# A recurrent attention layer: PSUM banks redistributed, and the attention placed behind the key copies

### What does this kernel compute?

```python
def step(carry, seg):            # q, k, v: [B, H, 64, 64] of one segment
    mem, z = carry
    sq = elu(q) + 1.0
    sk = elu(k) + 1.0
    z = z + sk.sum(axis=-2, keepdims=True)
    scores = einsum('bhsd,bhtd->bhst', q, k) * scale
    att_dot = einsum('bhst,bhtv->bhsv', softmax(scores), v)
    att_mem = einsum('bhsd,bhdv->bhsv', sq, mem) / einsum('bhsd,bhdv->bhsv', sq, z)
    mem = mem + einsum('bhsd,bhsv->bhdv', sk, v)
    att = gate * att_mem + (1.0 - gate) * att_dot
    y = att.reshape(B, SEG, H * DV) @ Wout.T
    return (mem, z), y
```

### Which lines change?

The turned keys move from bank 0 to bank 3, the turned attention from bank 6 to bank 0, the spread gate from bank 1 to bank 6, and the K fills from bank 3 to bank 1, which they share with the V fills; the Q fills stay in bank 0. The waits follow the banks: the K fill waits for VectorE's copy of the V fill before, the Q fill for the placement of the attention two segments back, the V fill for the copy of the K fill, the turning of the keys for the score differences, the gate for the memory values before, and the turning of the attention for the copy of the Q fill. ScalarE calls `place_att(m - 2)` behind the copy of the K fill instead of at the start of the segment.

```diff
@@ -1236,7 +1236,8 @@
         FILLS_OF = [fill for f in range(FILLS) for fill in ((K, f), (Q, f), (V, f))]
         A_SEGMENT = len(FILLS_OF) // NSEG
         FIRST_BANKS = (0, 1, 3, 4, 5)
-        LATER_BANKS = (3, 0, 1)
+        LATER_BANKS = (1, 0, 1)
+        K_TURNED, ATT_TURNED = 3, 0
 
         def chunked(r):
 
@@ -1329,8 +1330,6 @@
                         pe.wait_ge(a.prob_t_done, m)
                     if n == 0:
                         pe.wait_ge(a.kept_act, 2 * FILLS * (b + 1))
-                    if m and (m - 1) // NSEG < BATCH - 1:
-                        pe.wait_ge(a.kept_act, kept_by_act((m - 1) // NSEG + 1, A_SEGMENT * ((m - 1) % NSEG)))
                     for j in range(PAIRS):
                         for g, h in QUARTERS:
                             mm = pe.matmul(bank[2 + g][HALVES[h ^ g], j * DK:(j + 1) * DK], q_t[HALVES[h], b % 2, n, 2 * j + g, :],
@@ -1344,23 +1343,22 @@
                     mm.then_inc(done, 1)
 
                 def turn_k(m):
+                    pe.wait_ge(a.sdiff_done, m + 1)
                     if m:
                         pe.wait_ge(a.sk_done, m)
-                        pe.wait_ge(a.kept_act, kept_by_act((m - 1) // NSEG + 1, A_SEGMENT * ((m - 1) % NSEG) + 1)
-                                   if m - 1 < SEGMENTS - NSEG else 16 * BATCH)
-                    turn(k_t, m, 0, a.k_turned)
+                    turn(k_t, m, K_TURNED, a.k_turned)
 
                 def spread_gate(m):
 
                     pe.wait_ge(a.diag_done, rows_so_far(m))
-                    pe.wait_ge(a.kept_dve, min(FILLS + m + 1, FILLS * BATCH))
-                    pe.matmul(bank[1], half_ones[:], diag_gz[:].rearrange("p g v -> p (g v)"),
+                    if rows_so_far(m) > 1:
+                        pe.wait_ge(a.att_mem_done, rows_so_far(m) - 1)
+                    pe.matmul(bank[6], half_ones[:], diag_gz[:].rearrange("p g v -> p (g v)"),
                               start=True, stop=True).then_inc(a.gb_done, 1)
 
                 def memory_rows(m):
                     pe.wait_ge(a.sq_done, rows_so_far(m))
                     pe.wait_ge(a.mem_g_done, rows_so_far(m))
-                    pe.wait_ge(a.att_t_done, 4 * m)
                     if m >= 3:
                         pe.wait_ge(a.y_scaled, (m + 1) // 2 - 1)
                     for j in range(PAIRS):
@@ -1400,12 +1398,14 @@
 
                 def turn_att(m):
                     pe.wait_ge(a.att_done, m + 1)
+                    pe.wait_ge(a.kept_act, kept_by_act((m + 1) // NSEG + 1, A_SEGMENT * ((m + 1) % NSEG) + 1)
+                               if m + 1 < SEGMENTS - NSEG else 16 * BATCH)
                     if m:
                         pe.wait_ge(a.att_t_done, 4 * m)
                     if has_memory(m):
                         pe.wait_ge(a.att_mem_done, rows_so_far(m))
                     for j in range(PAIRS):
-                        mm = pe.transpose(bank[6][:, j * P:(j + 1) * P],
+                        mm = pe.transpose(bank[ATT_TURNED][:, j * P:(j + 1) * P],
                                           att[:, m % 2, 2 * j:2 * j + 2, :].rearrange("p g c -> p (g c)"), ident[:])
                     mm.then_inc(a.a_turned, 1)
 
@@ -1443,17 +1443,21 @@
                     if m >= 4 and m % 2 == 0:
                         turn_back(m // 2 - 2)
                     if filling:
+                        if m:
+                            pe.wait_ge(a.kept_dve, FILLS + m)
                         fill(b + 1, A_SEGMENT * n)
                     if has_memory(m - 1):
                         memory_rows(m - 1)
                     new_memory(m)
                     if filling:
+                        if m >= 2:
+                            pe.wait_ge(a.att_t_done, 4 * (m - 1))
                         fill(b + 1, A_SEGMENT * n + 1)
                     if m + 1 < SEGMENTS:
                         scores(m + 1)
                     values(m)
                     if filling:
-                        pe.wait_ge(a.kept_dve, FILLS + m)
+                        pe.wait_ge(a.kept_act, kept_by_act(b + 1, A_SEGMENT * n))
                         fill(b + 1, A_SEGMENT * n + 2)
                     if m:
                         turn_att(m - 1)
@@ -1483,7 +1487,7 @@
                     act.wait_ge(a.a_turned, m + 1)
                     if m >= 4:
                         act.wait_ge(a.y_done, m // 2 - 1)
-                    turned = bank[6].rearrange("p (m h c u) -> p m h c u", m=GH, h=2, u=T4)
+                    turned = bank[ATT_TURNED].rearrange("p (m h c u) -> p m h c u", m=GH, h=2, u=T4)
                     for g in range(2):
                         for h in range(2):
                             act.activation(att_t[HALVES[h], m // 2 % 2, :, g, m % 2 * 32:m % 2 * 32 + 32].rearrange("p c (m u) -> p m c u", u=T4),
@@ -1506,14 +1510,12 @@
                 for m in range(SEGMENTS):
                     b, n = m // NSEG, m % NSEG
                     filling = b + 1 < BATCH
-                    if m >= 2:
-                        place_att(m - 2)
                     if m >= 4 and m % 2 == 0:
                         keep_y(m // 2 - 2)
                     act.wait_ge(a.k_turned, m + 1)
                     if m:
                         act.wait_ge(a.dm_done, m)
-                    act.activation(sk[:].rearrange("p j c -> p (j c)"), bank[0], ACT.Relu, scale=-1.0).then_inc(a.neg_k_done, 1)
+                    act.activation(sk[:].rearrange("p j c -> p (j c)"), bank[K_TURNED], ACT.Relu, scale=-1.0).then_inc(a.neg_k_done, 1)
                     act.wait_ge(a.neg_k_done, m + 1)
                     act.activation(sk[:], sk[:], ACT.Exp, scale=-1.0).then_inc(a.exp_k_done, 1)
                     if m:
@@ -1522,6 +1524,8 @@
                     act.activation(prob1_t[:].rearrange("p j c -> p (j c)"), bank[2], ACT.Copy).then_inc(a.prob_t_done, 1)
                     if filling:
                         keep_fill(b + 1, A_SEGMENT * n)
+                    if m >= 2:
+                        place_att(m - 2)
                     if n:
                         if m >= 3 and rows_so_far(m - 2) > 0:
                             act.wait_ge(a.om_done, rows_so_far(m - 2))
@@ -1611,7 +1615,7 @@
                     if rows_so_far(m) > 1:
                         v.wait_ge(a.om_done, rows_so_far(m) - 1)
                     v.wait_ge(a.mem_done, m // NSEG * (NSEG - 1) + m % NSEG)
-                    v.tensor_tensor(mem_g[:, :, 0:DK], bank[1].rearrange("p (g w) -> p g w", g=GH), mem[:, m % 2],
+                    v.tensor_tensor(mem_g[:, :, 0:DK], bank[6].rearrange("p (g w) -> p g w", g=GH), mem[:, m % 2],
                                     ALU.mult).then_inc(a.mem_g_done, 1)
 
                 def memory_values(m):
@@ -1676,7 +1680,7 @@
                     if has_memory(m - 1):
                         scaled_memory(m - 1)
                     v.wait_ge(a.exp_k_done, m + 1)
-                    v.scalar_tensor_tensor(sk[:].rearrange("p j c -> p (j c)"), bank[0], 1.0, sk[:].rearrange("p j c -> p (j c)"),
+                    v.scalar_tensor_tensor(sk[:].rearrange("p j c -> p (j c)"), bank[K_TURNED], 1.0, sk[:].rearrange("p j c -> p (j c)"),
                                            ALU.add, ALU.max).then_inc(a.sk_done, 1)
                     if m >= 4 and m % 2 == 0:
                         scale_rows(m // 2 - 2)
```

### Where does the old version spend its time?

The page is one execution under the profiler, slowest core; times in us unless marked ns, Lnnn a source line. Parts: engine busy times, 40 slices in busy tenths (PEclk is TensorE's granted clock), DMA queues, the critical chain, the costliest instruction groups (busy, mean ns, idle before and its releaser), DMA issues. The chain is left out here.

```text
span 1478.1 us, 35077 instructions
## 1 busy us (share of the span) xinstructions
PE 1183.1 (80%) x14065; PEld 718.6 (49%) x14065; DVE 910.7 (62%) x2165; ACT 837.3 (57%) x1361; POOL 386.5 (26%) x324
## 2 busy tenths in 40 slices
PE   6539896478687887878785489999999999999866
PEld 5327675123232333333233246666666666666655
DVE  6760231322777866677656527777777777777764
ACT  1204342277566766766661137677767676767663
POOL 3007001212313222131301003333333333333343
PEclk9999999599798998989895599999999999999998
DMA  9201211000000000000000013222222222222210
GB/s 272 69 2 46 66 33 31 1 1 14 9 6 14 0 13 7 6 12 2 14 6 8 0 64 83 63 63 63 63 63 63 63 63 64 63 63 63 63 35 7
DMA packets 120064, 60.64 MB, mean 41 GB/s; under 512 B 77577, under 2 KB 108659, under 8 KB 119921
## 3 DMA queue, kind: packets, MB, share of 16 engines
q1 hardware_dynamic: 117872, 54.92, 13.3%
q0 software_dynamic: 2048, 3.71, 0.9%
HBM read 33.53 MB, written 25.56 MB: 40 GB/s over the span
## 5 line engine op out<-in xcount | busy, mean ns | idle before, releaser
L963 ACT ACTIVATE probs<-ps 128x1024 f32<-128x1024 f32 x256 | 251.7, 1028 | 39.0 <-PE ps L803 38.4
L817 PE MATMUL ps<-probs,v_aug 128*32 128x512 f32 x1024 | 150.4, 662 | 0.7 <-ACT probs L963 0.7
L1559 POOL TENSOR_TENSOR att<-att,att_mem 128x512 f32<-128x512 f32 x56 | 71.3, 1274 | 245.3 <-DVE att_mem L1623 245.3
L803 PE MATMUL ps<-qk_t 32*128 32x512 f16 x512 | 99.5, 415 | 42.1 <-ACT probs L963 39.6
L1553 POOL TENSOR_TENSOR att<-att_dot,one_less_gate 128x512 f32<-128x512 f32 x64 | 83.8, 1310 | 130.9 <-DVE att_dot L1605 130.9
L803 PEld LDWEIGHTS ps<-qk_t 32*128 32x128 f16 x512 | 23.3, 92 | 184.5 <-ACT probs L963 108.1
L497 ACT ACTIVATE x<-ps,b_t 128x512 f32<-128x512 f32 (+2 forms) x88 | 50.3, 585 | 100.0 <-PE ps L443 98.7
L1500 ACT ACTIVATE prob<-prob 128x512 f32<-128x512 f32 x64 | 40.4, 631 | 116.6 <-DVE prob L1594 116.6
L1489 ACT ACTIVATE att_t<-ps 64x256 f32<-64x256 f32 x256 | 96.6, 377 | 16.6 <-PE ps L1408 11.8
L1480 ACT ACTIVATE k_t<-ps 128x512 f32<-128x512 f32 x64 | 67.1, 1048 | 31.0 <-PE ps L1321 30.6
L830 PE MATMUL ps<-wgu_t,xq_t 128*128 128x352 f32 x128 | 59.9, 602 | 23.1 <-DVE ffn_h L1062 21.2
(11 more groups left out here) (276 smaller groups left out, 2627.5 us busy)
## 6 DMA issues: line engine op xcount, KB each, us to landing
vd<-v_stage SPq DMA_DIRECT2D x64, 256.0 KB, 2.0
v_rows<-vd SPq DMA_DIRECT2D x256, 64.0 KB, 2.5
xs<-zeros SPq DMA_DIRECT2D x1, 2240.0 KB, 10.9
rows<-xs SPq DMA_DIRECT2D x7, 320.0 KB, 5.8
ys<-rows SPq DMA_DIRECT2D x7, 320.0 KB, 2.5
x<-in_L_attn_x SPq DMA_DIRECT2D x8, 256.0 KB, 4.7
x_b<-in_L_attn_x SPq DMA_DIRECT2D x8, 256.0 KB, 2.9
out<-x_all SPq DMA_DIRECT2D x32, 64.0 KB, 2.0
```

The costliest lines, as they stand in the source:

```text
L803: mm = pe.matmul(bank[2 * (m % 2) + k], qk_t[rows_j, g, 1, kb * P:(kb + 1) * P], qk_t[rows_j, g, 0, :], start=True, stop=True)
L817: mm = pe.matmul(bank[4][32 * j:32 * j + 32, :], v_aug[:, kb, g * HG + j, :], probs0[:, (m - 1 + j // 2) % 4, j % 2 * TOK:(j % 2 + 1) * TO ...
L963: act.activation(probs0[:, m % 4, :], ps[:, 2 * (m % 2):2 * (m % 2) + 2, :].rearrange("p a n -> p (a n)"), ACT.Exp, scale=SCALE0).then_inc ...
L1559: g.tensor_tensor(att[:, m % 2], att[:, m % 2], att_mem[:], ALU.add).then_inc(a.att_done, 1)
```

### What were the times without the change?

| | us |
|---|---|
| median of 3 runs (lowest to highest) | 1486.23 (1481.14 to 1498.04) |
| the profiled execution's own time | 1479.81 |
| its span | 1478.1 |
| PE busy, whole span | 1183.1 (80%) |
| DVE busy | 910.7 (62%) |
| ACT busy | 837.3 (57%) |
| PE busy of 976 to 1048 us (8 segments) | 67.36 of 72.00 |
| ACT busy of the same | 52.08 of 72.00 |
| DVE busy of the same | 55.67 of 72.00 |

### Faster or slower?

New time over old: 1.0342, so slower.

| | before | changed |
|---|---|---|
| median, us (lowest to highest) | 1484.55 (1481.14 to 1498.04) | 1530.5 (1527.73 to 1533.4) |
| span of the profiled execution, us | 1478.1 | 1529.9 |
| ratio to before | | 1.0342 (95% interval 1.0306 to 1.0379) |

The account below looks back on a forecast made before the run. TensorE was taken to set the pace in the second layer. The new query fill wait adds 73 us and shorter gate and sk waits remove 17 us: +56 us, 1540 us predicted from 1485 us, range 1522 to 1562 us.

Parts of the forecast that it names:

- TensorE sets the pace in the second layer: Second layer: through its filling segments TensorE is busy about 94% of the time and waits only briefly.
- A new wait of the query fill for the placement: Filling segments: query fill starts at about 1014.05 instead of 1012.49 us; 49 x 1.5 = 73 us added.
- the segments with n = 1: Seven segments where the new wait was not to count, because the memory matmul waited for sk anyway.
- The gate's wait for VectorE's value copy: Second layer, gate's matmul: the change takes this wait away, 9.7 us in 19 cases.
- the waits of the memory matmuls for sk: Second layer: ScalarE begins the key features before placing the attention, removing an estimated 7 us of 15.1 us.
- Nothing of the new wait is made up later: Everything behind the query fill shifts with it, and the next placement again waits for the next key fill.
- A lower clock for a less busy TensorE: Upward reach of the range, to 1562 us: TensorE, less busy, might be granted less than its full clock.
- The sum: Whole kernel: 73 us added and 17 us removed, +56 us, 1540 us from 1485 us.

### Why was the prediction right?

The changed kernel is 3.4% slower (1530.5 against 1484.55 us; 1540 from 1485 was forecast, with a range of 1522 to 1562). **The cause is the place of the attention's placement in ScalarE's order.** The query fill, TensorE's projection of a part of the next batch's queries, now writes the bank from which ScalarE reads the turned attention, and ScalarE begins to read it only after it has copied the key fill. TensorE therefore stands idle before 54 query fills, 67.0 us in all. With the placement moved back to the start of the segment and all new banks kept, that wait was gone and the kernel took 1469.02 us, against 1479.11 us for the kernel before on the same chip (ratio 0.9918); with the placement moved by one place, ahead of the key copy, 3.2 us of the wait were left and it took 1465.27 us (ratio 0.9888). With the old banks and the placement moved behind the key copy, the memory rows, which there share its bank, waited for it for 149.0 us, and the kernel took 1678.54 us.

Point by point:

- *TensorE sets the pace in the second layer.* Right. It was busy for 67.36 of 72.00 us between 976 and 1048 us before, and what its waits grew by in all, 49.0 us of idle time, lengthened the layer by 41.1 us; the rest is 7.6 us less of busy time, whose cause is not shown. Changed, the same window reads:

```profile
976.00:1048.00 72.00, 60.86 (x1213) 42.91 (x1214) 50.01 (x97) 48.88 (x89) 23.60 (x21) 1.00 0.21 57
```

  60.86 of 72.00 us, with the clock at 1.00 in both.
- *A new wait of the query fill for the placement, 1.5 us a segment in 49 segments, 73 us.* The mechanism was right, both factors were off, and the errors cancelled in part: the wait was 1.24 us on the mean, in 54 segments, 67.0 us. The size: 1.5 us came from adding 1.59 us of placement to the end of the key copy, but the first placement copy starts 0.2 us before the recorded end of the key copy (1012.31 against 1011.45 + 1.06), and the wait was 1.31 us. In the segments without an output projection before them the memory rows start 0.2 us later than the key fill's end allows, and the wait is 1.11 us. The number: the segments with n = 1, the second of each batch, were left out because their memory matmuls waited for sk (the key features) anyway. By that rule the count is 48 and not 49, as the very first segment has no placement to wait for. But the same change shortened the chain to sk, so TensorE came earlier and met the placement there too: the six such segments waited 1.44 us each, as here:

```profile
981.08 0.70 PE L1384 MATMUL ps<-v_rows,sk 64*64 64x65 f32 x32 [0.41 <-DVE sk L1683]
983.22 1.08 PE L1322 MATMUL ps<-xn_t_all,wq_t 128*64 128x256 f32 x8 [1.44 <-ACT att_t L1493]
```

- *The gate's wait for VectorE's value copy goes, 9.7 us; the waits of the memory matmuls for sk shrink by 7 us.* The first went as forecast (10.3 us over the whole layer, to nothing). The second was mis-sized: 15.3 fell to 4.3 us, 11.0 us. 3.0 of the 11.0 came in the last batch (4.2 to 1.2 us from 1405 us before and 1458 us after to the end), the other 8 come from the six filling segments with n = 1 that have a placement, where 1.81 us each became 0.41. There the new 1.44 us and the 1.40 us saved cancel. The forecast took these segments out of the cost because of their wait for sk, and then took the shortening of that same wait off once more.
- *Nothing of the new wait is made up later.* Right: the wait recurs in every filling segment from m = 2 to m = 55, which are the 54 cases.
- *A lower clock for a less busy TensorE, as the upward reach of the range.* On the whole it did not come: the second layer's clock is 0.98 in both kernels. For a few us it came behind three of the six waits of 1.44 us (0.58 from 1142.9 to 1147 us), but the kernel before has such stretches too, behind its 1.81 us waits for sk in segments with n = 1 (0.72 from 1113 to 1118 us). With old banks and the placement behind the key copy, where the waits were 2.74 us, it did come: the layer's clock was 0.89.
- *The sum.* +56 us was forecast from about 1485. The second layer gave 41.1 us between the two profiled executions and the medians 46. The measured terms add up to 67.0 - 10.3 - 11.0 = 45.7 us. That this is so near to 46 is in part luck: the profiled executions also have 7.6 us less of busy time in the layer and 10.6 us more ahead of it, and neither was forecast.

The Trainium skill, page "Perfetto Trace Analysis", section "Optimization Strategy", says that the same gap repeating on the engine that should be saturated can mean that there is not enough SBUF or PSUM for the next tile. The trace has such a gap, 54 times, and the next tile did lack a bank. But the number of banks was not what had to change: with the same 8 banks and the same sharing, an earlier reader removed it.

### What carries over to other kernels?

Two tiles that share a buffer are free of cost only if the reader of the first is done before the writer of the second arrives. So whenever a buffer is reassigned, write down for each bank what the reading engine has in front of that read in its own order, and compare its end with the writer's start; here the key copy in front of 1.6 us of placement was enough to cost 3.4%, and with the placement one place earlier the same bank map was 1.1% faster than the kernel before (95% interval 0.4 to 1.8%). When a change also shortens another chain, work out the arrival times again before any segment is left out of a sum: the wait that would have hidden the new one may be what the change removes.

### What did the runs show of the hardware?

- TensorE's granted clock did not fall behind any of the 48 idle gaps of 1.10 to 1.32 us in the changed kernel: each query fill behind them took 1.08 us. Behind three of the six gaps of 1.44 us it did, with query fills of 1.24, 1.77 and 1.97 us (1224.32, 1142.94 and 1385.51 us). These six are the segments in which the memory matmul had already waited 0.41 us for sk. One such stretch, from the start of the query fill on:

```profile
1142.90:1147.00 4.10, 4.05 (x73) 2.79 (x74) 1.12 (x2) 1.85 (x3) 0.26 (x1) 0.58 0.10 23
```

- Behind gaps of 2.63 to 2.75 us, with old banks and the placement behind the key copy, the clock fell more often than not: 33 of 48 query fills took 1.54 to 1.98 us, the others 1.08 us (1021.60 and 1002.00 us are one of each). The layer's clock fell from 0.98 to 0.89, which went with 55.5 us of busy time on top of 126.5 us of idle time. The Trainium skill, page "TensorE: Matmul & The Clock Gate", section "HAM oscillation — how this bites in real kernels", tells of matmuls that wait between short chunks of work and start the next one throttled; this trace agrees, with 1.97 against 1.08 us.
- On ScalarE, a copy that follows another one can start about 0.2 us before the recorded end of the first (1012.31 against 1012.51 us in the changed kernel).
- The part ahead of the first value store, the same in all five kernels, took between 857.7 and 879.1 us in the five profiled executions, with TensorE's clock between 0.87 and 0.84. The difference of the two spans, 51.8 us, would have put 10.6 us of it down to the change. Why its clock differs from one execution to the next stays open.
